# Five column chunks in place of four, with the mixing of features led by fewer steps

## The diff under test

The chunks become 4, 8, 12, 16 and 24 tiles, so that there are 80 units in place of 64. Units of the first chunk have two pairs in place of four, those of the second four in place of eight, and those of the third six in place of eight. 15 steps lead in place of 22; one step every two pairs goes on until step 28 and not 54, and later steps come every 11/4 pairs, not 13/4. The buffers of the mix keep 40 tiles, with their slots laid out anew; the split of a late tile waits for the end of the old chunk whose slots it takes. The ring of node transposes has six entries, and the bias matmul of a unit comes after its first pair, not its third.

```diff
@@ -12,18 +12,18 @@
 ROWS = 512
 QT = ROWS // P
 HT = 4
-CHUNKS = (8, 16, 16, 24)
+CHUNKS = (4, 8, 12, 16, 24)
 AR = 5
 RING = 6
 ACCS = 3
 XR = 2
 XH = 3
 XS = 3
-NR = 5
+NR = 6
 SQ = 32
 SCRATCH = 1024
-LEAD = 22
-EARLY = 54
+LEAD = 15
+EARLY = 28
 BEHIND = 7
 AHEAD = 2
 EPS = 1e-05
@@ -77,7 +77,7 @@
 
         if j < EARLY:
             return 2 * (j - LEAD)
-        return 2 * (EARLY - LEAD) + 13 * (j - EARLY) // 4
+        return 2 * (EARLY - LEAD) + 11 * (j - EARLY) // 4
 
     def taken(j):
 
@@ -104,7 +104,11 @@
 
     def slot(tile):
 
-        return (tile - base[2]) % TILES if tile >= base[2] else tile + CHUNKS[2]
+        return tile - base[3] if tile >= base[3] else tile + CHUNKS[3]
+
+    def old_chunk(tile):
+
+        return max(c for c in range(3) if slot(base[c]) <= slot(tile))
 
     def x_step(tile):
 
@@ -142,8 +146,8 @@
         fin = sb("fin", [P, 2, ROWS])
         y_sb = sb("y_sb", [P, 2, QT, F])
         o_sb = sb("o_sb", [P, 2, QT, F])
-        mix_hi = sb("mix_hi", [P, CHUNKS[2] + CHUNKS[3], F], F32R)
-        mix_lo = sb("mix_lo", [P, CHUNKS[2] + CHUNKS[3], F], F32R)
+        mix_hi = sb("mix_hi", [P, CHUNKS[3] + CHUNKS[4], F], F32R)
+        mix_lo = sb("mix_lo", [P, CHUNKS[3] + CHUNKS[4], F], F32R)
         mix_raw = sb("mix_raw", [P, 2, F])
         xT = sb("xT", [P, XS, ROWS])
         xT_hi = sb("xT_hi", [P, XH, ROWS], F32R)
@@ -390,9 +394,9 @@
             def hi_of_mix(tile):
 
                 act.wait_ge(summed, tile + 1)
-                if tile >= base[3]:
-
-                    act.wait_ge(used, chunk_end[0] if slot(tile) < slot(base[1]) else chunk_end[1])
+                if tile >= base[4]:
+
+                    act.wait_ge(used, chunk_end[old_chunk(tile)])
                 nc.scalar.copy(mix_hi[:, slot(tile)], mix_raw[:, tile % 2]).then_inc(mix_hi_done, 1)
 
             def mix_step(j):
@@ -801,7 +805,7 @@
                     step_d(step_at[x - 1])
                 if x - 2 in ends:
                     turn(ends[x - 2])
-                if x == first[u] + 2 and u in bias_at:
+                if x == first[u] and u in bias_at:
                     bias_term(u)
 
 
```

## What the kernel has to compute

```python
node = x @ W1                                   # N x 16
hw = jnp.einsum('nc,kcf->nkf', x, W2)           # N x 16 x 128
mix = jnp.einsum('nk,nkf->nf', node, hw)        # N x 128
y = jax.nn.relu(adj @ mix + node @ b)
out = layernorm(x + y, eps=1e-05)               # over the 128 features
```

## The kernel as it stood

| | |
|---|---|
| time, median of 3 runs | 917.76 us (917.42 to 918.2) |
| the profiled execution's own time | 917.83 us |
| its span in the profile | 916.1 us |
| TensorE (PE) busy | 897.3 us, 98% |
| VectorE (DVE) busy | 858.5 us, 94% |
| ScalarE (ACT) busy | 726.0 us, 79% |
| GpSimd (POOL) busy | 281.1 us, 31% |
| mean granted TensorE clock | 0.995 |

### One profiled run, no edit

How to read it: one execution, slowest core, us unless ns; L and a number is a source line. 1 busy time by engine, 2 the same in 40 slices (tenths; PEclk the granted TensorE clock), 3 DMA queues, 4 the chain that set the end, 5 groups by cost and what they waited for, 6 DMA issues and landing times.

```text
span 916.1 us, 12840 instructions
## 1 busy us (share of the span) xinstructions
PE 897.3 (98%) x3952; PEld 737.2 (80%) x3952; DVE 858.5 (94%) x1421; ACT 726.0 (79%) x1262; POOL 281.1 (31%) x257
## 2 busy tenths in 40 slices
PE   5999999999999999999999999999999999999997
PEld 3788888888888888888888888888888888888885
DVE  6999999999999999999999999889999999999996
ACT  6788888888777777778777777777788788788884
POOL 4853564474324426244436242222000000000000
PEclk8999999999999999999999999999999999999999
DMA  8156777787877777787877777878999999999991
GB/s 332 53 208 241 292 260 281 261 313 292 313 293 290 288 296 300 282 312 279 301 279 307 285 308 280 317 275 336 392 378 402 409 394 409 411 399 409 410 394 77
DMA packets 44852, 283.04 MB, mean 309 GB/s; under 512 B 4976, under 2 KB 5488, under 8 KB 12016
## 3 DMA queue, kind: packets, MB, share of 16 engines
q1 hardware_dynamic: 42480, 278.15, 79.1%
q10 hardware_dynamic: 2304, 4.06, 1.2%
HBM read 278.00 MB, written 4.19 MB: 308 GB/s over the span
## 4 chain that ended last, share of the span: by engine, by line
PE 94%; DVE 2%; issue 1%; DMA 1%; ACT 1%; SPq 0%; DVEq 0%
PE bank L745 25%; PE bank L747 25%; PE bank L750 25%; PE bank L712 6%; PE bank L720 6%; PE bank L717 6%; DMA a_ring<-adj 1%; PE bank L784 1%; DVE part L542 1%; DVE lo_ring L492 1%; PE bank L690 1%; PE bank L762 0%; ACT hi_ring L414 0%; ACT o_sb L440 0%; DVE parts L510 0%
## 5 line engine op out<-in xcount | busy, mean ns | idle before, releaser
L492 DVE TENSOR_TENSOR lo_ring<-a_ring,hi_ring 128x1024 fp32r<-128x1024 f32 x512 | 612.8, 1237 | 35.4 <-ACT hi_ring L414 34.4
L414 ACT CAST hi_ring<-a_ring 128x1024 fp32r<-128x1024 f32 x510 | 528.7, 1058 | 114.3 <-PE bank L750 113.2
L745 PE MATMUL bank<-hi_ring,mix_lo 128*128 128x512 f32 x1024 | 399.9, 390 | 0.0
L747 PE MATMUL bank<-hi_ring,mix_hi 128*128 128x512 f32 x1024 | 398.5, 389 | 0.0
L750 PE MATMUL bank<-lo_ring,mix_hi 128*128 128x512 f32 x1024 | 315.3, 389 | 0.0
L750 PEld LDWEIGHTS bank<-lo_ring,mix_hi 128*128 128x128 f32 x1024 | 192.2, 188 | 40.1
L747 PEld LDWEIGHTS bank<-hi_ring,mix_hi 128*128 128x128 f32 x1024 | 192.3, 188 | 39.4
L745 PEld LDWEIGHTS bank<-hi_ring,mix_lo 128*128 128x128 f32 x1024 | 192.3, 188 | 39.4
L324 POOL TENSOR_TENSOR scaled<-scaled 128x512 f32<-128x512 f32 x64 | 83.3, 1302 | 332.6 <-DVE lo_ring L492 330.0
L387 ACT ACTIVATE scaled<-bank,node 128x128 f32<-128x128 f32 x512 | 145.4, 369 | 22.8 <-PE bank L720 12.7
L712 PE MATMUL bank<-w_hi,xT_hi 128*128 128x512 f32 x256 | 101.7, 397 | 6.7 <-DVE part L542 3.5
(11 more groups left out here) (46 smaller groups left out, 262.3 us busy)
## 6 DMA issues: line engine op xcount, KB each, us to landing
a_ring<-adj SPq DMA_DIRECT2D x256, 1024.0 KB, 5.3
xT<-x_cols SPq DMA_DIRECT2D x16, 256.0 KB, 5.1
x_blk<-x_rows SPq DMA_DIRECT2D x16, 256.0 KB, 5.3
out<-o_sb ACTq DMA_DIRECT2D x15, 256.0 KB, 7.5
acc_sb<-W SPq DMA_DIRECT2D x4, 256.0 KB, 5.3
out<-o_sb SPq DMA_DIRECT2D x1, 128.0 KB, 1.7
out<-o_sb ACTq DMA_DIRECT2D x1, 128.0 KB, 1.8
acc_sb<-W SPq DMA_DIRECT2D x1, 64.0 KB, 1.9
```

The source lines that it names most:

```text
L414: nc.scalar.copy(hi_ring[:, x % RING], a_ring[:, i % AR, 2 * (x % 2):2 * (x % 2) + 2]).then_inc(hi_done, 1)
L492: nc.vector.tensor_tensor(lo_ring[:, x % RING], a_ring[:, i % AR, 2 * (x % 2):2 * (x % 2) + 2], hi_ring[:, x % RING], ALU.subtract).then_i ...
L745: nc.tensor.matmul(sums, mix_lo[:, slot(t + n)], hi_ring[:, s, n], start=(x == first[u] and n == 0), stop=False)
L747: nc.tensor.matmul(sums, mix_hi[:, slot(t + n)], hi_ring[:, s, n], start=False, stop=False)
```

## Forecast, written ahead of the run

The prediction took TensorE to bound the kernel, its 897 us of busy time unchanged. From 917.8 us it took 1.7 in the lead, added 1.0 for VectorE and 0.6 for ScalarE: 917.7 us, range 914.8 to 921.5.

## On the chip

Run time went up by 0.71%.

The changed kernel takes 924.27 us, median of 4 runs (923.07 to 924.69), against 917.59 us (916.75 to 918.2) for the kernel before in the same comparison: a ratio of 1.0071, 95% interval 1.0059 to 1.0082. It is slower by 0.7%, outside the predicted range. The profiled execution took 924.27 us, with a span of 922.5 us; before it was 916.1.

The account below looks back on a forecast made before the run.

Parts of the forecast that it names:

- VectorE's additions: Before the last chunk: sixteen more additions on VectorE of 681 ns, 10.9 us of extra work.
- ScalarE's copies: New first chunk: accumulators wanted again four pairs after their unit ends, while ScalarE still copies; 0.6 us of cost.
- VectorE's slack: Second and third chunks: VectorE needs 5.16 and 5.0 us against TensorE's 5.16; 1 us of new TensorE waits.
- The strongest rival: VectorE short by 0.3 us per unit in chunks two and three, first-chunk stalls: 924 us; slower overall had chance 0.32.
- The saving in the lead: In the lead, about half of TensorE's 3.5 us wait for VectorE's combining goes: 1.7 us saved, never above 3.5.
- The first term: The 1.7 us taken off for TensorE's shorter wait in the lead, with 7 of 22 steps moved among the pairs.

## Review

### Why the prediction was wrong

The prediction was 917.7 us, about no change; the kernel takes 924.27 us against 917.59, a ratio of 1.0071 (interval 1.0059 to 1.0082).

**What was missed, and is the main cause.** The prediction priced the lead, VectorE's additions and ScalarE's copies. It gave no term to the last line of the diff, which moves each bias matmul (the one that adds `node @ b` for a group of 512 nodes) from behind the third pair of its unit to behind the first. This is the step that failed. No matmul that stands behind it in the program went ahead of it: after 143.02 us TensorE started none until 147.24 us, though VectorE's low part of the next pair had been there since before 138 us. The bias matmul of node group 5 now stands after pair 52, while the VectorE instruction that it needs (the low part of the transposed node scales, `nT`) stands behind pair 56 in VectorE's program. TensorE stops for 3.84 us at this one matmul. Behind the stop it runs at its lower clock: between 147.24 and 153.31 us it starts 14 matmuls, most of them 0.43 us apart where 0.227 us is the rule, so 6.1 us for what takes 3.2, another 2.9 us. Together that is 6.7 us, and the spans of the two profiled executions differ by 6.4.

Three runs bear it out. With this one matmul moved to a unit of the next chunk and all else of the change kept, the kernel took 917.55 us beside 917.77 for the kernel before (ratio 1.0001, 0.9992 to 1.0011). With the bias matmuls after the third pair of their units again, it took 918.13 us (1.0004, 0.9995 to 1.0014): the 18 matmuls that then come between fill 4.1 us. And that one line of the diff alone, in the kernel before, made it slower by 4.1 us (921.63 against 917.52), with a new stop of 2.2 us at one bias matmul.

On the clock, the Trainium skill ("TensorE: Matmul & The Clock Gate", section "Wait — 56ns, not 53.3ns?") says that back-to-back matmuls of 512 columns start 426.7 ns apart while the array is cold. This trace agrees: from 147.81 to 152.93 us they start 0.42 to 0.43 us apart, at a granted clock of 0.50.

**VectorE's slack was judged well, its price was not.** The prediction said that in the new second chunk VectorE would need 5.16 us for each mix step with its pairs, where TensorE needs 5.16, and put 1 us of waits there. With the bias matmul out of the way VectorE was busy 34.91 of 35 us from 145 to 180 us, and TensorE had no wait from 75 us to the last chunk. The term measured 0. Two details of the working were off without changing this: TensorE's 22.5 matmuls at 0.227 us are 5.11 us, and the price of 1.0 us for a pair on VectorE is below the 1.24 us that its low part alone takes on average, so that a pair was priced too low and a step too high.

The strongest rival put 0.3 us at each of 32 units and came to 924 us. Its own terms give more: 917.8 - 1.7 + 9.6 is 925.7 us, before any stall in the first chunk. And its 924 us matched the time by a wrong mechanism: with the second chunk's 16 additions cut to a sixty-fourth of their columns, which took 8.4 us off VectorE, the kernel still took 923.61 us and still waited 3.1 us at the bias matmul.

**The saving in the lead came, but not out of the wait that was named.** It was put at 1.7 us, half of the 3.5 us that TensorE waits there for VectorE's combining. That wait stayed: the changed kernel waits 3.6 us, in three stops where there were four, and the other kernels with the shorter lead waited 3.1 to 3.6. Of the 3.6 us 3.2 lie in two stops, at 21 and 35 us, each behind VectorE's transposes for a new node group, and a lead of 15 steps has both as one of 22 had. Yet by 44 us the changed kernel had started 120 matmuls, and four other kernels with the shorter lead 118, 115, 115 and 115, where both kernels with the longer lead had started 112. At 0.227 us each that is 0.7 to 1.8 us ahead. With pairs to do earlier, TensorE stands behind VectorE's pace for a shorter time; that this is where the gain comes from was not tested.

**ScalarE's copies in the first chunk.** The prediction put 0.6 us there. Four short stops before the first matmul of a unit, 0.1 to 0.4 us each and about 1.2 us with the 0.1 us more that pass before the second matmul of each, stand between 52 and 71 us, at units whose accumulator ScalarE is just copying out. With the copies one pair earlier in ScalarE's program they went (139 matmuls in the window from 44 to 75 us, not 133), so the mechanism was right and the term about half of what it measured. The time hardly moved with it, 917.33 us beside 917.55, which the spread of the runs (916.67 to 918.61) covers; part of the gain went at a new stop for a low part at 107 us, about 0.5 us between starts.

**The rest of the sum.** Without the stop the net of the change is nil, as the sum said, though by other numbers. In the profiled execution with the one bias matmul moved, TensorE was 6 matmuls ahead of the kernel before at 44 us (118 against 112, 1.4 us) and lost those 6 again by 75 us, where both had started 249; from there to the last chunk neither waited. So about 1.4 us of gain in the lead and not 1.7, as much of loss in the first chunk and not 0.6, and 0 in the later ones and not 1.0. The first term varies: kernels whose programs are the same up to there had started 115 to 120 matmuls by 44 us.

### What to carry to other kernels

When a diff moves one instruction in an in-order program, compare its new position with the position of what it waits for in the other engine's program, for each instance: here 15 of 16 bias matmuls had room and one wanted VectorE four pairs ahead. Then add up times and not only places, because the producer's lead at that point counts too: list what stands ahead of the wanted instruction in the producer's program (here 7.0 us from the start of the transposes) and what the consumer can still do meanwhile. A stop can cost more than its length when the clock falls with it (here 6.7 us for 3.84), so ask the granted clock for the stretch behind a wait.

### What the runs showed of the hardware that I had not expected

The clock fell with some single stops of TensorE and not with others, and the length of the stop did not decide it alone. With the stop of 3.84 us the granted clock was 0.50 from 147 to 153 us. With that of 3.1 us, in the kernel with the second chunk's additions cut short, it was 0.68 on average over 149 to 154 us. With the 2.2 us stop at 86 us, in the kernel before with the bias line alone, it stayed at 1.00. But in the same trace a stop of 2.06 us in the lead, which ended at 21.73 us, was followed by the lower level:

```profile
22.80:26.10 3.30, 3.30 (x9) 2.52 (x8) 3.10 (x10) 1.53 (x6) 2.54 (x5) 0.50 0.10 40
```

The kernel with the short additions shows the same behind a stop of 2.15 us in its lead (0.50 from 22.6 to 25.9 us). The kernel before had no stop at all from 44 us to the last chunk, and the upper level throughout that stretch.

The bias line alone cost the kernel before 4.1 us (921.63 against 917.52), though it wants VectorE only two pairs ahead, while the changed kernel with its bias matmuls after the third pair wanted the same two pairs, at pair 54, and waited for nothing. From the transposes to the end of `nT` VectorE took about 6.9 us at pair 16 and 7.7 at pair 54; so what differs is how far ahead the transposes stood. The traces show that: when VectorE began the low part ahead of its transposes, TensorE was two pairs behind it in the first case (pair 14 against 16, at 77.93 us) and four in the other (pair 50 against 54, at 139.39 us). Both times VectorE had just waited for ScalarE's high part of that pair, 1.00 and 0.70 us, and ScalarE for the matmuls of the mix step that it scales next. These steps are scaled three pairs behind their matmuls at pair 16 and five at pair 54, which fits the difference; no run changed that distance by itself.
